# A copy of half the queries in PSUM for the shifted score products, each made by VectorE in two instructions

## The chip, the cores and the metric

The kernel runs on one core of a Trainium2 chip. The metric is the device time of one execution in microseconds (us), as the median of several runs. The engines are TensorE (PE; its weight loads are PEld), VectorE (DVE), ScalarE (ACT), GpSimd (POOL) and SyncE (SP). Each works through a list of instructions of its own, and they meet at semaphores. SBUF is the on-chip memory of all of them; PSUM is the one that TensorE writes, and VectorE and ScalarE read and write it too.

## The reference

Two layers, each with an attention and a feed-forward part. The change touches the second layer's attention, which compares each token with 16 earlier tokens at fixed distances and not with all of them:

```python
OFFSETS = [(1 << j) * tau for j in range(N_SCALES) for tau in range(N_TAPS)]
...
for off in OFFSETS:
    if off == 0:
        ks_ = k
    elif off >= N:
        ks_ = jnp.zeros_like(k)
    else:
        ks_ = _shift(k, off)
    scores.append(jnp.einsum('bhnd,bhnd->bhn', q, ks_) * scale)
scores = jnp.stack(scores, axis=-1)
scores = scores + pos_bias.T[None, :, None, :]
attn = jax.nn.softmax(scores, axis=-1)
```

There are 8 sequences of 256 tokens, 16 heads, and 8 numbers per head. The offsets below 256 are 0, 1, 2, 3, 4, 6, 8, 12, 16, 24, 32, 48, 64, 96, 128 and 192. For each the query of token n is multiplied, number by number, with the key of token n − offset, and the 8 products are added. All tensors are float32.

## The kernel before

Queries `q`, keys `kk` and values `vv` lie in SBUF with one partition for each pair of sequence and head (8 x 16 = 128), and in a partition 8 rows (the numbers of a head) of 256 tokens. An offset's product is thus one elementwise multiplication of 8 rows of w = 256 − offset tokens. I name a product, and the sum that follows it, by its width: w256 is offset 0, w64 is offset 192.

`QK_BY` deals the 16 offsets out. GpSimd makes w256, w253, w248, w232, w192 and w64 (line 1046). VectorE makes the other ten (`score_product`, line 1257), in the order w255, w252, w254, w244, w250, w224, w240, w208, w128, w160. The twelve products that are not `own` (w254, w250, w240, w128) are summed by TensorE (`score_sums`, line 1410), each by 8 matmuls with the identity, in the order of falling width, into two PSUM banks in turn. ScalarE takes each sum out (`take_sums`, line 1149). The four `own` ones VectorE adds up itself (line 1263), directly behind the product.

VectorE's products go to two buffers in turn: `prod` (w255, then the four own ones) and `xn` (w252, w244, w224, w208, w160). A product into `xn` waits until TensorE has summed the one before it there:

```python
buf = prods["dve"][k % 2]
if k >= 2 and DVE_ORDER[k - 2] in QK_SUMS:
    dve.wait_ge(qk_sum, QK_SUMS.index(DVE_ORDER[k - 2]) + 1)
```

GpSimd likewise has two buffers: w248 waits for the sum of w256, w232 for that of w253, w192 for that of w248, w64 for that of w232. Between w253 and w248 it makes the 16 inverse roots of the feed-forward part (line 1049), which wait for VectorE's `var2` (line 1270) and for which ScalarE's tanh (line 1163) waits. TensorE has other work between the sums: 16 transposes behind w252 (line 1416, waiting for the tanh), 64 matmuls of the experts behind w244 (line 1424).

When all sums are out and the four own scores have their bias (line 1173), VectorE takes the maximum over the offsets (line 1281), and the softmax and all that is left of the kernel follow.

`acc_p` is a PSUM tensor of four banks of 512 float32. Banks 2 and 3 take the score sums, banks 0 and 1 hold the transposed `bT` until ScalarE has copied it out (line 1139), and stand empty until TensorE's denominators behind the softmax.

Of the kernel before, what the change touches and what calls it, by code (L numbers as in the profile page):

```python
# [13 lines left out]
ALU = mybir.AluOpType  # L14
ACT = mybir.ActivationFunctionType
# [3 lines left out]
BATCH, SEQ, D = 8, 256, 128  # L19
# [4 lines left out]
HEADS, HD = 16, 8  # L24
# [74 lines left out]
def build(nc, a, out):  # L99
    ctx = ExitStack()  # L100
    with ctx:
# [795 lines left out]
        def layer1_block():  # L897

            att_d = nc.dram_tensor("a1_att_d", [BATCH, HEADS, HD, SEQ], F32, kind="Internal").ap()
            with ExitStack() as c:  # L900
                r = lambda n, s, dt=F32: sb(f"l1_{n}", s, dt, c=c)
                sem = lambda n: c.enter_context(nc.semaphore(f"l1_{n}"))
# [11 lines left out]
                q, kk, vv = (r(n, [P, HD, SEQ]) for n in ("q", "k", "v"))  # L914
# [17 lines left out]
                acc_p = c.enter_context(nc.psum_tensor("l1_acc", [P, 4, BANK], F32))  # L932
# [13 lines left out]
                HP = HD // 2  # L946
                acc_top = acc_p[:, 2:4, :].rearrange("p b q -> p (b q)").rearrange("p (d n) -> p d n", d=HP)
                acc_low = acc[:, HP:HD, :]
                lgj = lg[:, :, :].rearrange("p b (j d) -> p (b j) d", d=D)
                lgb = lambda n: lg[:, 2 * (n % 2):2 * (n % 2) + 2, :].rearrange("p b q -> p (b q)")  # L950

# [6 lines left out]
                    "clipped", "slot_tr", "sq2", "var2_ready", "rstd2_ready", "tanhed", "slot_tr2", "xt_out", "y_prod", "y_ready",  # L958
                    "br_ready", "bT_tr", "bT_out", "pool_prod", "dve_prod", "own_red", "qk_sum", "sum_out", "sc_in", "sc_sub", "sc_exp", "sc_ready", "m_ready", "fin_last", "sg_done"))
                (lgb_ready, exb, sum_ready, fours_ready, twos_ready, sum2_ready, den_ready, inv_ready, ct, yb_ready, yb_out, pv_prod, pv_add, pv_low,  # L960
                 att_ready, att_back, gated, proj, silu2, fin, out_stored, wout_loaded) = map(sem, (
                    "lgb_ready", "exb", "sum_ready", "fours_ready", "twos_ready", "sum2_ready", "den_ready", "inv_ready", "ct", "yb_ready", "yb_out", "pv_prod", "pv_add", "pv_low",
                    "att_ready", "att_back", "gated", "proj", "silu2", "fin", "out_stored", "wout_loaded"))

                group_of = lambda buf, g: buf[:, GT * g:GT * g + GT, :]
                over_n = lambda x: x[:, :].unsqueeze(2).broadcast_to([P, NS, SEQ])
# [23 lines left out]
                with nc.Block() as block:  # L990
# [109 lines left out]
                    def _(act):  # L1100
# [41 lines left out]
                        def take_sums(count):  # L1142

                            for _ in range(count):
                                i = taken[0]
                                s = QK_SUMS[i]
                                off, w = OFFS[s], SEQ - OFFS[s]
                                act.wait_ge(qk_sum, i + 1)
                                ins = nc.scalar.activation(sc[:, s, off:SEQ], acc_p[:, 2 + i % 2, 0:w], ACT.Identity, bias=mb[:, s:s + 1])
                                ins.then_inc(sum_out, 1)  # L1150
                                taken[0] += 1
# [4 lines left out]
                        for j in range(NPT):  # L1156
                            act.wait_ge(slot_tr, j // 4 + 1) if j % 4 == 0 else None
                            last = nc.scalar.activation(XT0[:, j, :], lgj[:, j, :], ACT.Square, accum_out=var2[:, j:j + 1])
                        last.then_inc(sq2, 1)
                        take_sums(2)  # L1160
                        act.wait_ge(rstd2_ready, 1)
                        for j in range(NPT):
# [7 lines left out]
                        for n, s in enumerate(QK_OWN):  # L1170
                            off = OFFS[s]
# [43 lines left out]
                    def _(dve):  # L1215
# [34 lines left out]
                        def score_product(k):  # L1250

                            s = DVE_ORDER[k]
                            off, w = OFFS[s], SEQ - OFFS[s]
                            buf = prods["dve"][k % 2]
                            if k >= 2 and DVE_ORDER[k - 2] in QK_SUMS:
                                dve.wait_ge(qk_sum, QK_SUMS.index(DVE_ORDER[k - 2]) + 1)
                            ins = nc.vector.tensor_tensor(buf[:, :, 0:w], q[:, :, off:SEQ], kk[:, :, 0:w], ALU.mult)  # L1257
                            if s in QK_SUMS:
                                ins.then_inc(dve_prod, 1)
                            else:  # L1260
                                n = QK_OWN.index(s)
                                link(ins)
                                nc.vector.tensor_reduce(sc[:, s, off:SEQ], buf[:, :, 0:w].rearrange("p d n -> p n d"), AX.X, ALU.add).then_inc(own_red, 1)  # L1263
                                dve.wait_ge(own_red, n + 1)

                        dve.wait_ge(qkv_back, 16 * 3 * BATCH)
                        score_product(0)
                        score_product(1)
                        dve.wait_ge(sq2, 1)
                        nc.vector.tensor_scalar(var2[:, :], var2[:, :], 1.0 / D, EPS, ALU.mult, ALU.add).then_inc(var2_ready, 1)  # L1270
                        dve.wait_ge(sc_in, 1)
                        for k in range(2, len(DVE_ORDER)):
                            score_product(k)
                        dve.wait_ge(eb_loaded, 16 * XPT)
# [219 lines left out]

        layer0_block()
        layer1_block()


# [30 lines left out]
```

## Time and profile before

| | us |
|---|---|
| median of 3 runs | 563.75 (563.45 to 564.06) |
| the profiled execution, its own time | 565.45 |
| its span, first to last instruction | 563.7 |
| TensorE busy | 450.4 (80%) |
| VectorE busy | 425.3 (75%) |
| GpSimd busy | 374.7 (66%) |
| ScalarE busy | 244.1 (43%) |

The span is the profiler's; the time holds some 1.7 us around it. Busy shares are means over stages with different limits. The stage of the score products is some 50 us of the 563.7.

### The profile page before, as it was taken

Reading aid. Unit: us, or ns where it says so; the run is one execution under the profiler, and the core shown is the slowest. Engines: PE = TensorE matmul, PEld = TensorE weight load, DVE = VectorE, ACT = ScalarE, POOL = GpSimd, SP = SyncE. Lnnn points to the kernel's source line nnn. Section 1 sums busy time; section 2 is a strip of 40 time slices with the busy share of each in tenths; the row PEclk is TensorE's granted clock in tenths of the full one; section 3 lists DMA queues with packets and bytes.
Section 4 is the critical chain, followed back from the end, with each engine's and each line's share of the span. In section 5 each row is a group of like instructions: output and inputs, shape, how many; then the busy total and the mean of one; then the engine's idle time right before and its main releaser. Section 6 shows DMA issues by size and latency. Waiting matters only on the chain.

```text
span 563.7 us, 7946 instructions
## 1 busy us (share of the span) xinstructions
PE 450.4 (80%) x2605; PEld 347.8 (62%) x2605; DVE 425.3 (75%) x707; ACT 244.1 (43%) x495; POOL 374.7 (66%) x240
## 2 busy tenths in 40 slices
PE   3945989997650586999999968988974999987592
PEld 3933767765540363554555527888963999977592
DVE  6592644573239949999999967995989778889964
ACT  2315455555353255666665654501560232330240
POOL 5007435573773017999999995950778999999207
PEclk9967979999895599999999999998987999998987
DMA  7712223411121049992000000000000000000312
GB/s 215 222 39 82 59 55 76 77 35 39 52 58 28 0 195 154 167 267 38 0 0 0 0 0 2 0 12 0 1 1 0 2 1 0 1 0 1 111 39 76
DMA packets 29189, 29.64 MB, mean 53 GB/s; under 512 B 3827, under 2 KB 24819, under 8 KB 28518
## 3 DMA queue, kind: packets, MB, share of 16 engines
q1 hardware_dynamic: 26886, 24.58, 17.8%
q0 software_dynamic: 2272, 4.66, 3.7%
q8 instruction: 18, 0.29, 0.2%
q14 instruction: 13, 0.11, 0.1%
HBM read 20.37 MB, written 8.86 MB: 52 GB/s over the span
## 4 chain that ended last, share of the span: by engine, by line
POOL 37%; DVE 10%; PE 6%; issue 5%; ACT 3%; POOLq 0%; DVEq 0%
POOL l_Z L1029 10%; POOL prod L1068 8%; POOL l_Z L1025 8%; POOL l_q L1075 5%; PE l_acc L1410 4%; DVE prod L1257 1%; DVE l_xs L1281 1%; DVE sc L1263 1%; POOL l_ew L1058 1%; POOL sc L1080 1%; DVE l_ew L1299 1%; DVE xn L1257 1%; PE l_acc L1463 1%; ACT sc L1191 1%; POOL l_ew L1060 1%
## 5 line engine op out<-in xcount | busy, mean ns | idle before, releaser
L314 POOL DMA_INDIRECT l_xg<-l_x_d,l_source x39 | 38.4, 984 | 58.6 <-PE l_lg L446 28.3
L1373 PE MATMUL l_acc<-l_Z,l_xs 128*128 128x512 f32 x128 | 63.2, 616 | 7.6 <-POOL l_Z L1029 6.9
L1025 POOL TENSOR_TENSOR l_Z<-l_Z,l_am 128x1024 f32<-128x1024 f32 x32 | 61.3, 1915 | 5.5 <-DVE g_ffn L1222 5.5
L1068 POOL TENSOR_TENSOR prod<-sc,l_v 128x2048 f32<-128x2048 f32 (+15 forms) x16 | 60.1, 3755 | 5.1 <-ACT sc L1194 3.2
L1029 POOL TENSOR_TENSOR l_Z<-l_Z,l_sr 128x1024 f32<-128x1024 f32 x32 | 61.4, 1919 | 1.5 <-DVE l_sr L1228 1.5
L1441 PE MATMUL l_lg<-xhl,ph 128*128 128x256 f32 (+1 forms) x128 | 48.8, 381 | 0.0
L1121 ACT ACTIVATE l_Z<-l_Z 128x1024 f32<-128x1024 f32 x32 | 33.9, 1060 | 26.5 <-POOL l_Z L1025 26.5
L1361 PE MATMUL l_lg<-ph,l_xth 128*128 128x512 f32 x64 | 43.2, 675 | 1.8 <-DVE g_ffn L1222 1.7
L1114 ACT ACTIVATE l_Z<-l_lg 128x1024 f32<-128x1024 f32 x32 | 32.7, 1023 | 22.4 <-PE l_lg L1364 22.4
L1219 DVE TENSOR_REDUCE l_am<-l_Z 128x32 f32<-128x1024 f32 x32 | 38.0, 1188 | 5.5 <-ACT l_Z L1114 4.7
L1373 PEld LDWEIGHTS l_acc<-l_Z,l_xs 128*128 128x128 f32 x128 | 21.7, 189 | 32.0 <-issue 20.0
L1226 DVE TENSOR_REDUCE l_sr<-l_Z 128x32 f32<-128x1024 f32 x32 | 38.7, 1209 | 2.5 <-ACT l_Z L1121 2.5
L759 DVE TENSOR_TENSOR l_fu<-l_sg,l_lg 128x256 f32<-128x256 f32 x39 | 16.3, 419 | 31.3 <-ACT l_sg L573 31.1
L1222 DVE TENSOR_REDUCE g_ffn<-l_lg 128x1024 f32 (+1 forms) x32 | 38.8, 1211 | 0.0
L1444 PE MATMUL l_lg<-l_bT,rows 128*128 128x256 bf16 (+1 forms) x128 | 36.9, 289 | 0.0
L1442 PE MATMUL l_lg<-xhl,ph 128*128 128x256 f32 (+1 forms) x128 | 36.7, 287 | 0.0
L1443 PE MATMUL l_lg<-xhl,pl 128*128 128x256 f32 (+1 forms) x128 | 36.4, 285 | 0.0
L1463 PE MATMUL l_acc<-s_att,l_Z 128*128 128x128 f32 x256 | 32.8, 294 | 3.2 <-DVE l_Z L1307 3.2
L1463 PEld LDWEIGHTS l_acc<-s_att,l_Z 128*128 128x128 f32 x256 | 32.5, 210 | 3.8 <-issue 3.6
L467 PEld LDWEIGHTS l_acc<-l_wd,l_fuT 128*128 128x128 f32 x156 | 23.1, 201 | 16.4 <-issue 14.8
L467 PE MATMUL l_acc<-l_wd,l_fuT 128*128 x156 | 26.9, 298 | 7.5 <-ACT l_fuT L579 4.4
L1075 POOL TENSOR_TENSOR l_q<-l_q,prod 128x1020 f32<-128x1020 f32 (+14 forms) x15 | 30.3, 2017 | 1.2
(296 smaller groups left out, 1287.7 us busy)
## 6 DMA issues: line engine op xcount, KB each, us to landing
l_y_d<-l_yo SPq DMA_DIRECT2D x39, 64.0 KB
a_qkv_d<-sc SPq DMA_DIRECT2D x2, 1024.0 KB, 4.8
x_res<-in_x SPq DMA_DIRECT2D x4, 256.0 KB, 3.8
sc<-in_gating SPq DMA_DIRECT2D x1, 1024.0 KB, 8.3
sc<-in_up SPq DMA_DIRECT2D x1, 1024.0 KB, 10.6
l_x_d<-xn SPq DMA_DIRECT2D x4, 256.0 KB, 6.6
prod<-in_phiT SPq DMA_DIRECT2D x1, 1024.0 KB, 4.8
a_qkv_d<-prod SPq DMA_DIRECT2D x1, 1024.0 KB, 8.8
```

What stands on the lines that cost most here:

```text
L314: nc.gpsimd.indirect_dma_start(xg[:, j % X_SLOTS, :], None, xd, bass.IndirectOffsetOnAxis(ap=source[:, j:j + 1], axis=0)).then_inc(x_got[j ...
L467: last = nc.tensor.matmul(yp, fuT[:, f, :], wd[:, bass.ds(expert[j], 1), f, :].squeeze(1), start=f == 0, stop=f == 1)
L1025: nc.gpsimd.tensor_tensor(zhalf(v), zhalf(v), over_slots(am, v), ALU.subtract).then_inc(zs, 1)
L1029: nc.gpsimd.tensor_tensor(zhalf(v), zhalf(v), over_slots(sr, v), ALU.mult).then_inc(dn, 1)
L1068: nc.gpsimd.tensor_tensor(prod[:, k, :, off:], sc[:, t:t + 1, off:].broadcast_to([P, HD, SEQ - off]), vv[:, :, 0:SEQ - off], ALU.mult).the ...
L1075: nc.gpsimd.tensor_tensor(acc_low[:, :, off:], acc_low[:, :, off:], prod[:, k, HP:HD, off:], ALU.add).then_inc(pv_low, 1)
L1222: nc.vector.tensor_reduce(bh, lg_half(v).rearrange("p (n s) -> p s n", s=SLOTS), AX.X, ALU.max).then_inc(mx, 1)
L1226: nc.vector.tensor_reduce(part_of(sr, v), zhalf(v), AX.X, ALU.add).then_inc(sm, 1)
L1361: nc.tensor.matmul(lg[:, n, :], xth[:, k, :], ph[:, sl], start=True, stop=False)
L1373: last = nc.tensor.matmul(acc_p[:, n, :], xs[:, k, :], Z[:, k, n * BANK:(n + 1) * BANK], start=False, stop=True, skip_group_check=True)
L1441: nc.tensor.matmul(dst, ph[:, sl], xh[:, tokens], start=True, stop=False)
L1463: last = nc.tensor.matmul(y_p[:, t * D:(t + 1) * D], E[k][:, jj, t * P:(t + 1) * P], Y[:, jj, :], start=jj == 0, stop=jj == NPT - 1)
```

## The change

ScalarE copies the upper four of the 8 rows of `q` to banks 0 and 1 of `acc_p` (`q_top`), behind its 16 squares and ahead of the first `take_sums`. From w254 on, VectorE makes each product in two instructions of four rows: the first reads the queries from `q_top`, the second from `q` as before. The keys come from SBUF in both, and both write SBUF. w255 and w252 stay whole. GpSimd's products are not touched.

```diff
+                q_top = acc_p[:, 0:2, :].rearrange("p b q -> p (b q)").rearrange("p (d n) -> p d n", d=HP)
...
                         last.then_inc(sq2, 1)
+                        act.wait_ge(qkv_back, 16 * 3 * BATCH)
+                        act.wait_ge(bT_out, 2)
+                        nc.scalar.activation(q_top, q[:, 0:HP, :], ACT.Copy).then_inc(q_top_ready, 1)
                         take_sums(2)
...
-                            ins = nc.vector.tensor_tensor(buf[:, :, 0:w], q[:, :, off:SEQ], kk[:, :, 0:w], ALU.mult)
+                            if k >= 2:
+                                nc.vector.tensor_tensor(buf[:, 0:HP, 0:w], q_top[:, :, off:SEQ], kk[:, 0:HP, 0:w], ALU.mult)
+                                ins = nc.vector.tensor_tensor(buf[:, HP:HD, 0:w], q[:, HP:HD, off:SEQ], kk[:, HP:HD, 0:w], ALU.mult)
+                            else:
+                                ins = nc.vector.tensor_tensor(buf[:, :, 0:w], q[:, :, off:SEQ], kk[:, :, 0:w], ALU.mult)
...
                         dve.wait_ge(sc_in, 1)
+                        dve.wait_ge(q_top_ready, 1)
                         for k in range(2, len(DVE_ORDER)):
                             score_product(k)
```

On VectorE, behind the two products that stay whole, this stood before (`l_q` is `q`, `l_k` is `kk`):

```order
370 L1270 TENSOR_SCALAR l_var<-l_var 128x16
371 L1257 TENSOR_TENSOR prod<-l_q,l_k 128x8x254
372 L1263 TENSOR_REDUCE sc<-prod 128x254
373 L1257 TENSOR_TENSOR xn<-l_q,l_k 128x8x244
374 L1257 TENSOR_TENSOR prod<-l_q,l_k 128x8x250
```

and this stands there now, with other line numbers (`l_acc` is `q_top`):

```order
370 L1278 TENSOR_SCALAR l_var<-l_var 128x16
371 L1262 TENSOR_TENSOR prod<-l_acc,l_k 128x4x254
372 L1263 TENSOR_TENSOR prod<-l_q,l_k 128x4x254
373 L1271 TENSOR_REDUCE sc<-prod 128x254
374 L1262 TENSOR_TENSOR xn<-l_acc,l_k 128x4x244
375 L1263 TENSOR_TENSOR xn<-l_q,l_k 128x4x244
376 L1262 TENSOR_TENSOR prod<-l_acc,l_k 128x4x250
377 L1263 TENSOR_TENSOR prod<-l_q,l_k 128x4x250
```

Each product of two SBUF tensors has become one that reads PSUM and SBUF and one, of half the size, that still reads two SBUF tensors; their order is otherwise as it was.

## Rows read from the trace of the kernel before

**Rows 1.** The page's part 4: the chain that ended last, by engine

```profile
POOL 37%; DVE 10%; PE 6%; issue 5%; ACT 3%; POOLq 0%; DVEq 0%
```

**Rows 2.** The chain over 344 to 420 us: start, us, what

```profile
346.06 14.01 PE l_acc L1410 x64
...
393.97 1.08 ACT sc L1173 x3
...
395.14 8.04 DVE l_xs L1281
```

**Rows 3.** Timeline of VectorE: start, us, instruction [idle before, releaser]

```profile
351.76 1.19 DVE L1270 TENSOR_SCALAR l_var<-l_var 128x16 f32<-128x16 f32 x1 [2.46 <-ACT l_Z L1158]
353.12 2.28 DVE L1257 TENSOR_TENSOR prod<-l_q,l_k 128x2032 f32<-128x2032 f32 x1 [0.17 <-PE l_acc L1410]
355.43 3.74 DVE L1263 TENSOR_REDUCE sc<-prod 128x254 f32<-128x2032 f32 x1
360.16 2.22 DVE L1257 TENSOR_TENSOR xn<-l_q,l_k 128x1952 f32<-128x1952 f32 x1 [0.99 <-PE l_acc L1410]
362.30 6.16 DVE L1257 TENSOR_TENSOR prod<-l_q,l_k 128x2000 f32<-128x2000 f32 x1
368.49 3.86 DVE L1263 TENSOR_REDUCE sc<-prod 128x250 f32<-128x2000 f32 x1
372.39 2.03 DVE L1257 TENSOR_TENSOR xn<-l_q,l_k 128x1792 f32<-128x1792 f32 x1
374.33 2.15 DVE L1257 TENSOR_TENSOR prod<-l_q,l_k 128x1920 f32<-128x1920 f32 x1
376.52 3.45 DVE L1263 TENSOR_REDUCE sc<-prod 128x240 f32<-128x1920 f32 x1
380.01 1.89 DVE L1257 TENSOR_TENSOR xn<-l_q,l_k 128x1664 f32<-128x1664 f32 x1
```

**Rows 4.** Timeline of GpSimd

```profile
353.03 2.93 POOL L1049 TENSOR_TENSOR l_rstd<-l_var,half 128x16 f32<-128x16 f32 x1
355.93 4.40 POOL L1046 TENSOR_TENSOR prod<-l_q,l_k 128x1984 f32<-128x1984 f32 x1
360.29 6.07 POOL L1046 TENSOR_TENSOR g_ffn<-l_q,l_k 128x1856 f32<-128x1856 f32 x1
366.32 5.50 POOL L1046 TENSOR_TENSOR prod<-l_q,l_k 128x1536 f32<-128x1536 f32 x1
375.94 1.68 POOL L1046 TENSOR_TENSOR g_ffn<-l_q,l_k 128x512 f32<-128x512 f32 x1 [4.12 <-PE l_acc L1410]
```

**Rows 5.** Timeline of TensorE

```profile
362.09 3.51 PE L1410 MATMUL l_acc<-prod,ident 128*128 128x248 f32 x16
...
375.69 3.19 PE L1410 MATMUL l_acc<-xn,ident 128*128 128x224 f32 x16
381.95 4.76 PE L1410 MATMUL l_acc<-xn,ident 128*128 128x208 f32 x16 [3.07 <-DVE xn L1257]
386.55 2.76 PE L1410 MATMUL l_acc<-prod,ident 128*128 128x192 f32 x16
```

**Rows 6.** Busy time in two stretches, and PEclk, the granted TensorE clock

```profile
382.00:384.00 2.00, 2.00 (x9) 1.98 (x10) 1.97 (x2) 0.00 (x0) 0.00 (x0) 0.76 0.00 0
384.00:387.00 3.00, 3.00 (x12) 2.94 (x11) 1.15 (x2) 0.25 (x1) 0.00 (x0) 0.59 0.00 0
```

**Rows 7.** Timeline of ScalarE: the first take_sums, behind the 16 squares

```profile
351.48 0.61 ACT L1149 ACTIVATE sc<-l_acc,mb 128x256 f32<-128x256 f32 x1
```

**Rows 8.** Groups by line and shape: count | busy us, mean ns | idle before

```profile
L1293 DVE TENSOR_TENSOR l_acc<-l_acc,prod 128x1000 f32<-128x1000 f32 x1 | 1.2, 1200 | 0.0
L1322 DVE TENSOR_TENSOR l_q<-l_q,l_xs 128x1024 f32<-128x1024 f32 x1 | 1.2, 1215 | 0.0
L1121 ACT ACTIVATE l_Z<-l_Z 128x1024 f32<-128x1024 f32 x32 | 33.9, 1060 | 26.5 <-POOL l_Z L1025 26.5
L283 POOL TENSOR_TENSOR l_rstd<-l_var,half 128x4 f32<-128x4 f32 x4 | 4.1, 1027 | 4.6 <-DVE l_var L653 4.6
```

More of the change, by code:

```diff
@@ L960, in layer1_block @@
                 (lgb_ready, exb, sum_ready, fours_ready, twos_ready, sum2_ready, den_ready, inv_ready, ct, yb_ready, yb_out, pv_prod, pv_add, pv_low,
-                 att_ready, att_back, gated, proj, silu2, fin, out_stored, wout_loaded) = map(sem, (
+                 att_ready, att_back, gated, proj, silu2, fin, out_stored, wout_loaded, q_top_ready) = map(sem, (
                     "lgb_ready", "exb", "sum_ready", "fours_ready", "twos_ready", "sum2_ready", "den_ready", "inv_ready", "ct", "yb_ready", "yb_out", "pv_prod", "pv_add", "pv_low",
-                    "att_ready", "att_back", "gated", "proj", "silu2", "fin", "out_stored", "wout_loaded"))
+                    "att_ready", "att_back", "gated", "proj", "silu2", "fin", "out_stored", "wout_loaded", "q_top_ready"))
                 group_of = lambda buf, g: buf[:, GT * g:GT * g + GT, :]
```

## The prediction

> **What bounds the kernel now.** I read the page's part 4 first: the largest share of the chain that ended last is GpSimd's [rows 1], most of it in other stages, so I went on to the chain of this stage [rows 2]. It runs through TensorE's first four sums (346.06 to 360.07), then wholly through VectorE until 381.9, then through TensorE's last four sums to ScalarE's bias (393.97) and VectorE's maximum at 395.14, on which all the rest waits. So what counts is when VectorE has finished product w208, for which TensorE sits idle 3.07 us [rows 5]. One microsecond there is one microsecond of the kernel, and something of TensorE's clock besides.
>
> In VectorE's timeline [rows 3] one row stands out. w250, 2000 elements, takes 6.16 us, where w254 with 2032 takes 2.28. The explanation is in GpSimd's timeline beside it [rows 4]. w232 starts at 360.29, just behind VectorE's w244 (360.16 to 362.38), and takes 6.07 us. GpSimd's w248, 1984 elements in 4.40, is 2.2 ns an element, so w232 (1856) should take 4.1: it stood still for VectorE's 2.1 us. Then w250, issued at 362.30, stands still until 366.36, where w232 ends, and ends 2.10 us later, at 368.46. GpSimd's w192, started at 366.32, ends at 371.82, 3.36 us behind w250's end; 1536 elements are 3.4. So products of two SBUF tensors on the two engines exclude one another, for the whole instruction, whoever asks first. VectorE's additions L1263 do not take part: that behind w254 (355.43 to 359.17) ran beside w248, and neither was long. A product with one operand in PSUM does not either: the 1000-element row of L1293, of the attention's accumulation, took 1.20 us in a stage full of GpSimd products, the same as L1322's two SBUF operands alone (1.215 for 1024) [rows 8].
>
> The Trainium skill, SBUF — State Buffer, section Who interferes with whom, says the same of VectorE instructions with two SBUF inputs against GpSimd instructions that read SBUF, and adds that issue order decides who blocks. The trace agrees: 6.16 us for one and 6.07 for the other. It is a rule against this change, since the lower half still has two SBUF inputs.
>
> **The change, step by step.**
>
> The copy. No row of ScalarE goes from SBUF to PSUM. The nearest is SBUF to SBUF with 1024 elements, 1.06 us [rows 8]; with bounds of 0.9 and 1.3 it runs from 351.48, where the first take_sums starts now [rows 7], to about 352.5. VectorE can't begin w254 before 353.12 [rows 3] in any case, so the new wait costs it nothing; cover is 0.5 us. The two take_sums behind it go out 1.1 us later. TensorE's third sum reuses the first one's bank, and then starts at about 353.1 instead of 352.97: 0.15 us at most, of which the transposes' wait for the tanh gives some back. The roots (L1049) took 2.93 us because w254 held them up: 353.03 to 355.96, with w254's end at 355.40. Four such roots take 1.03 alone [rows 8]. Behind an upper half that doesn't exclude them they are done at about 354.1, so the tanh is 1.8 us earlier; TensorE is busy with w252 until 360.07 and gains nothing.
>
> Splitting. A half of 1000 elements takes 1.20 and the next instruction starts 0.09 before its end (w244 to w250: 2.14 from start to start at 2.22 long), so two halves cost 2.22 where the whole costs 2.15 to 2.20. I take +0.07 a product, bounds 0 and 0.15.
>
> The lock, in the order of the program. From 353.12 w254's upper half runs to 354.3; its lower half asks at 354.25. GpSimd's w248 now follows the roots at about 354.1. Who asks first is nearly a tie, so both cases are walked.
> - GpSimd first: w248 ends at 358.5, the lower half at 359.6 (1.07: of a blocked instruction some 0.14 is already over when its turn comes, as in w250's 2.10 against 2.24). The addition ends at 363.3 (3.74). GpSimd's w232 waited behind the lower half and runs to 363.5, so both halves of w244 run free, to 365.5, just as TensorE wants them (362.09 + 3.51 = 365.6) [rows 5]. w250's upper half ends at 366.7, and its lower half asks at 366.6.
> - VectorE first: w254 ends at 355.4 as now, w248 at 359.7, w232 starts there. w244 waits for the sum of w252 as now, upper half 360.2 to 361.4, lower half blocked by w232 to 363.8, done at 364.9. w250's lower half asks at 365.9.
>
> GpSimd's w192 waits for the sum of w248, 365.6, and asks at about 365.7 to 365.9. In the first case it is ahead by 0.8 us, in the second by about 0.1. It then runs 3.4 us, to 369.2, and w250's lower half ends at **370.25**, where the whole w250 ends at 368.46 now: **+1.8 us**. The excluded time is not halved; the free half only gives GpSimd time to get in between.
>
> From there on VectorE is a chain without slack: addition 3.86, w224, w240, addition 3.45, w208 [rows 3]. Three split products add 3 x 0.07 = 0.2, and w240's lower half may wait 0.1 behind GpSimd's w64, which asks at 375.94 [rows 4]. w208 ends at 381.9 + 1.8 + 0.2 + 0.05 = 383.95: **+2.05**. w224 comes at 376.25 instead of before 375.69, so the sum of w224 ends 0.6 late, at 379.5, and is no hindrance.
>
> The clock. TensorE's idle time grows from 3.07 to 4.4 us. The sum of w208 took 4.76; at the rate of w192 (2.76 for 192 columns, the granted clock back at 1.00 for most of it) and w224 (3.19) it would be 3.0, and the granted clock was 0.76 and 0.59 in its two stretches [rows 6], between the levels 2.4 and 1.2 GHz. Wholly at 1.2 GHz it would be 5.9. So the longer pause costs 0 to 1.2 more; The present 4.76 is already 1.8 above the one and only 1.1 below the other. I take 0.25, nearer the lower bound, because the sum's end ran at 2.4 GHz again and I see no reason why that part should go.
>
> Behind it nothing changes: w160 waits for the sum of w208 as before, and its halves (0.8 each) lie beside the sum of w192.
>
> Sum: 1.8 + 0.2 + 0.05 + 0.25 = **+2.3 us**. The span of the profiled execution goes from 563.7 to 566.0, its own time from 565.45 to 567.75; the median of the runs shown lies 1.7 below the profiled time, so 563.75 + 2.3 = **566.05**.
>
> The Trainium skill, VectorE: DVE Perf Modes, section on the TRN2 errata, gives VectorE a fixed 120 cycles for a PSUM source against 58 for SBUF, at 0.96 GHz an estimate of 0.065 us for each upper half, and 0.2 for the three that count, with which the sum would be +2.5. The rows (1.200 for 1000 elements from PSUM, 1.215 for 1024 without) show nothing of it.
>
> **Rivals.**
> - *VectorE gets in ahead of w192* (faster). It needs the second case above, and w250's lower half asking before GpSimd's w192; the point is 0.1 us, at 365.8. Then w250 ends at 367.0, its addition at 370.9, w224 at 373, w240 at 375.1, its addition at 378.6. w208 must wait for the sum of w224, 375.69 + 3.19 = 378.88, and ends at 380.95. That is 0.95 earlier than now; more is not to be had from any speed of VectorE. TensorE's pause is 2.1 us, and if the clock then doesn't fall, up to 1.8 of the 4.76 comes back: −0.95 to −2.75, 561.0 to 562.8, middle 562. For it speaks the near tie at 354.2 (GpSimd's roots started 0.09 before w254 at 353.03 and still lost), against it that two ties must fall one way. **0.20.**
> - *The cost of a longer pause or of the halves is at its upper bound*: the whole sum of w208 at 1.2 GHz (+1.2 for 0.25) or halves at +0.15. +2.9 to +3.7, 566.7 to 567.5. The Trainium skill's PSUM figure would work in this direction. **0.10.**
> - *The change does nothing to the end*: if GpSimd and VectorE exchanged the port within an instruction, or w192 asked so late that only a part of its 3.4 us fell to VectorE, the gain and the loss would meet, −0.9 to +1.1 around 563.8. Rows 3 and 4 speak against an exchange within an instruction. The copy reaching past 353.12 would belong here too, at a few tenths. **0.10.**
> - My forecast, +1.8 to +2.9 (565.5 to 566.7): **0.60.**
>
> **Range and chances.** A measurement here tells about 0.2%, 1.1 us, from nothing. Slower holds the forecast and the second rival, 0.70; within 0.2% 0.10; faster 0.20. The range leaves out at most the better half of the faster case and what lies beyond the upper bound: 562.2 to 567.5. The likeliest case alone is 565.5 to 566.7.
>
> **What the profile after would show.** ScalarE's copy of about 1.06 us ending before 353. The roots about 1.1 us long, no longer 2.93. Upper halves at 1.0 to 1.2 us, never long. The lower half of w250 some 4 us long, ending near 370.2 with GpSimd's w192 unblocked at 3.4 us. TensorE's pause before w208 of 4.4 us. Most likely to be wrong is the order in which the two engines ask near 354.2 and 365.8: if the lower half of w250 is about 1 us long and w192 about 4.5, the first rival holds.

## The result, and the profile after

| | us |
|---|---|
| before, median of 7 runs | 564.06 (563.0 to 566.18) |
| changed, median of 7 runs | 568.99 (566.33 to 569.52) |
| ratio | 1.0072, 95% interval 1.0048 to 1.0096 |
| profiled execution: its time, its span | 568.99, 567.1 (before 565.45, 563.7) |

The changed kernel is slower, by about 4.1 us by the ratio and 3.4 by the spans. I had forecast +2.3 us and a range up to 567.5. The direction held; the size did not, and the median lies above the range. (The seven runs of the kernel before have a median of 564.06, 0.3 us above the 563.75 that I had counted from.)

VectorE's timeline of the changed kernel, the rows that answer to [rows 3]: start, us, instruction, and the idle time before it with its releaser.

```profile
344.92 2.28 DVE L1265 TENSOR_TENSOR prod<-l_q,l_k 128x2040 f32<-128x2040 f32 x1
...
354.35 1.21 DVE L1263 TENSOR_TENSOR prod<-l_q,l_k 128x1016 f32<-128x1016 f32 x1
...
360.39 1.17 DVE L1262 TENSOR_TENSOR xn<-l_acc,l_k 128x976 f32<-128x976 f32 x1 [1.05 <-PE l_acc L1419]
361.48 4.04 DVE L1263 TENSOR_TENSOR xn<-l_q,l_k 128x976 f32<-128x976 f32 x1
365.44 1.18 DVE L1262 TENSOR_TENSOR prod<-l_acc,l_k 128x1000 f32<-128x1000 f32 x1
366.55 3.68 DVE L1263 TENSOR_TENSOR prod<-l_q,l_k 128x1000 f32<-128x1000 f32 x1
...
382.88 1.01 DVE L1263 TENSOR_TENSOR xn<-l_q,l_k 128x832 f32<-128x832 f32 x1
...
398.44 8.00 DVE L1290 TENSOR_REDUCE l_xs<-sc 128x256 f32<-128x4352 f32 x1 [4.53 <-ACT sc L1177]
```

GpSimd's timeline, to be laid beside [rows 4]:

```profile
353.10 2.92 POOL L1050 TENSOR_TENSOR l_rstd<-l_var,half 128x16 f32<-128x16 f32 x1
...
360.36 4.13 POOL L1047 TENSOR_TENSOR g_ffn<-l_q,l_k 128x1856 f32<-128x1856 f32 x1
365.74 3.44 POOL L1047 TENSOR_TENSOR prod<-l_q,l_k 128x1536 f32<-128x1536 f32 x1 [1.25 <-PE l_acc L1419]
```

The one long product has become two long lower halves. w232 starts at 360.36, as VectorE begins w244's upper half (360.39), which does not exclude it; it runs its 4.13 us undisturbed (6.07 before), and w244's lower half stands until 364.49. w192 starts at 365.74, in w250's upper half, and the lower half stands until 369.18. In these two GpSimd no longer stands still for VectorE (its 1.25 us ahead of w192 are the wait for the sum of w248); VectorE stands still for GpSimd twice. w250 ends at 370.23 and w208 at 383.89, where I had 370.25 and 383.95.

TensorE's timeline, which answers to [rows 5], then its busy time by stretches with PEclk, the granted clock, third from the right, which answers to [rows 6]:

```profile
376.19 3.29 PE L1419 MATMUL l_acc<-xn,ident 128*128 128x224 f32 x16
383.95 5.91 PE L1419 MATMUL l_acc<-xn,ident 128*128 128x208 f32 x16 [4.47 <-DVE xn L1263]
389.65 2.97 PE L1419 MATMUL l_acc<-prod,ident 128*128 128x192 f32 x16
```

```profile
382.00:384.00 2.00, 0.05 (x1) 0.05 (x1) 2.00 (x3) 0.00 (x0) 0.00 (x0) 0.81 0.00 0
384.00:387.00 3.00, 3.00 (x9) 2.92 (x10) 2.96 (x3) 0.00 (x0) 0.00 (x0) 0.50 0.00 0
387.00:390.00 3.00, 3.00 (x11) 2.92 (x10) 0.05 (x2) 0.10 (x1) 0.00 (x0) 0.50 0.00 0
```

The sum of w208 in the kernel before, in narrower stretches than those of [rows 6]:

```profile
381.95:383.00 1.05, 1.05 (x6) 1.05 (x7) 1.05 (x1) 0.00 (x0) 0.00 (x0) 1.00 0.00 0
384.00:386.40 2.40, 2.40 (x9) 2.33 (x8) 0.97 (x1) 0.00 (x0) 0.00 (x0) 0.50 0.00 0
```

The pause is 4.47 us (3.07 before). The clock had fallen to 1.2 GHz by the time the sum of w208 began, all of it ran at that level, and a part of w192's too: 5.91 and 2.97 us for 4.76 and 2.76. Before, the first 1.05 us of the sum ran at 2.4 GHz and nearly all the rest at 1.2. Of the maximum's 3.2 us (measured from the start of w255, which takes out 0.07 us from earlier: 53.52 for 50.29 us), 1.92 are VectorE's delay to the end of w208 and 1.3 are clock: from start to start of the sums, 1.10 for that of w208 and 0.21 for that of w192.

### The profile page after: what moved, and what is told of

It is laid out like the page before. It is cut to its first block, busy times and chain, and to the rows that moved or that the text cites. A ratio compares the mean times of both kernels' runs of the same rounds, so it can differ in the third digit from the quotient of the medians.

```text
span 567.1 us, 7948 instructions
## 1 busy us (share of the span) xinstructions
PE 452.4 (80%) x2597; PEld 349.2 (62%) x2605; DVE 427.3 (75%) x715; ACT 244.7 (43%) x496; POOL 370.3 (65%) x240
## 4 chain that ended last, share of the span: by engine, by line
POOL 37%; DVE 10%; issue 5%; PE 5%; ACT 4%; POOLq 0%; DVEq 0%
POOL l_Z L1030 10%; POOL prod L1069 8%; POOL l_Z L1026 8%; POOL l_q L1076 5%; PE l_acc L1419 3%; DVE l_xs L1290 1%; DVE sc L1271 1%; POOL l_ew L1059 1%; POOL sc L1081 1%; DVE l_ew L1308 1%; DVE xn L1263 1%; PE l_acc L1472 1%; DVE prod L1263 1%; ACT l_Z L1159 1%; ACT sc L1195 1%
```

## The experiments

Every kernel's trace is measured by the same two distances from the start of w255: to the end of w208, and to the start of VectorE's maximum, at which the stage is over. They repeat better than the times, whose runs of one kernel spread over 3 us and more: two traces of the changed kernel give 38.97 twice, and 53.52 and 53.34.

| kernel | w208 made | maximum | time to before, 95% interval |
|---|---|---|---|
| before | 37.05 | 50.29 | |
| changed | 38.97 | 53.52 | 1.0048 to 1.0096 |
| changed, again | 38.97 | 53.34 | 1.0036 to 1.0080 |
| copy only | 41.23 | 54.75 | 1.0053 to 1.0116 |
| split only | 41.46 | 54.76 | 1.0056 to 1.0118 |
| SBUF half first | 39.89 | 53.85 | 1.0041 to 1.0086 |
| copy only, one sum later | 37.05 | 50.30 | 0.9995 to 1.0028 |
| changed, copy one sum later | 38.98 | 53.57 | 1.0024 to 1.0062 |
| SBUF half first, copy one sum later | 36.20 | 47.76 | 0.9947 to 0.9980 |
| changed, pause filled | 39.12 | 50.68 | 0.9991 to 1.0032 |
| before, w232 behind w244 | 36.49 | 49.73 | 0.9968 to 1.0009 |
| before, other sum order | 37.10 | 46.33 | 0.9904 to 0.9956 |
| before, both | 36.51 | 45.74 | 0.9883 to 0.9945 |
| SBUF half first, copy later, sum order | 36.21 | 45.61 | 0.9882 to 0.9944 |

**The changed kernel again.** No edit.

> The changed kernel once more, on the chip of the others. Its trace had 3.3 us in the stage (maximum at 398.44 for 395.14); the measured time differed by 4.1 us. If the stage is all, repeated rounds give +3.1 to +3.6 us; if something outside the stage adds, +4 or more, and a stage other than this one is longer in the trace.

The ratio was 1.0058, 3.3 us, against a stage that was 3.05 us longer; the rest of the trace, from the maximum on, was 168.65 us, before 168.56. So the stage is all of it, and the first measurement's 4.1 was this with its scatter.

**The copy without the split.** Every product whole again:

```diff
-                            if k >= 2:
+                            if k >= 99:
```

> The changed kernel with ScalarE's copy and VectorE's wait for it, but with every product whole and from SBUF as before. If the loss is the lower halves' wait for GpSimd (my theory), this is the kernel before: w208 done at about 381.9, VectorE's maximum starting at about 395.2, time within 0.3 us of before. Rival, that the copy or the wait for it costs (it moved TensorE's third sum by 0.26 us): the maximum 0.5 us or more later.

My theory missed by 4.5 us, and this was the run that taught most. VectorE's timeline:

```profile
357.72 6.16 DVE L1265 TENSOR_TENSOR xn<-l_q,l_k 128x1952 f32<-128x1952 f32 x1 [1.10 <-PE l_acc L1419]
363.80 5.47 DVE L1265 TENSOR_TENSOR prod<-l_q,l_k 128x2000 f32<-128x2000 f32 x1
```

TensorE's, and GpSimd's:

```profile
350.56 3.65 PE L1419 MATMUL l_acc<-g_ffn,ident 128*128 128x253 f32 x16 [0.15 <-ACT sc L1150]
```

```profile
357.69 4.13 POOL L1047 TENSOR_TENSOR g_ffn<-l_q,l_k 128x1856 f32<-128x1856 f32 x1
363.07 4.09 POOL L1047 TENSOR_TENSOR prod<-l_q,l_k 128x1536 f32<-128x1536 f32 x1 [1.25 <-PE l_acc L1419]
```

The copy (1.17 us in the changed kernel) puts off ScalarE's first take_sums, TensorE waits 0.15 us for the bank, and the sum of w252, for which w244 waits, ends that much later.

(I take the start of a row as the moment at which its instruction asks; the time that it stands still lies inside the row.) Before, w244 asked at 360.16 and w232 at 360.29 [rows 3, 4]: VectorE was ahead by 0.13 us. Now GpSimd is, by 0.03, and w244 and w250 both stand behind a GpSimd product. A delay of 0.15 us on TensorE costs 4.5 at the end.

**The copy without the split, one sum later.**

```diff
+                        take_sums(1)
                         act.wait_ge(qkv_back, 16 * 3 * BATCH)
                         act.wait_ge(bT_out, 2)
                         nc.scalar.activation(q_top, q[:, 0:HP, :], ACT.Copy).then_inc(q_top_ready, 1)
-                        take_sums(2)
+                        take_sums(1)
```

> Copy without split again, but with the copy behind the first of the two sums that ScalarE takes out, not ahead of it. Theory: the copy cost 4.5 us in the stage only because it held TensorE's third sum up by 0.15 us, so that VectorE's w244 asked after GpSimd's w232. Moved, w244 asks first again: w244 2.2 us long, w250 6.1, the maximum 50.3 us behind the start of w255 as before (54.8 with the copy ahead), time within 0.5 us of before. Rival, that the copy costs by itself (traffic, the occupied banks): still near 54.8, some 4 us slower.

As expected: 37.05 and 50.30, before's values to 0.01 us. The copy, its PSUM banks and VectorE's wait cost nothing; its place did.

**The split without the copy.** Both halves read `q`:

```diff
-                                nc.vector.tensor_tensor(buf[:, 0:HP, 0:w], q_top[:, :, off:SEQ], kk[:, 0:HP, 0:w], ALU.mult)
+                                nc.vector.tensor_tensor(buf[:, 0:HP, 0:w], q[:, 0:HP, off:SEQ], kk[:, 0:HP, 0:w], ALU.mult)
```

> Products split in two, but both halves read the queries from SBUF; no copy. Theory (each instruction with two SBUF inputs asks for the port anew, and GpSimd gets in between): w244's second half waits for w232 to about 365.4, and w250's first half for w192 to about 369.9; w250 ends near 372, w208 near 385.7, the maximum at 399.5 to 400.5, time 4 to 5.5 us over before. Rival, that reading PSUM is what costs: no later than before, maximum near 395.5.

VectorE's timeline shows the walk as forecast, the second half of w244 behind w232 and the first half of w250 behind w192:

```profile
361.04 5.09 DVE L1260 TENSOR_TENSOR xn<-l_q,l_k 128x976 f32<-128x976 f32 x1
366.05 4.42 DVE L1259 TENSOR_TENSOR prod<-l_q,l_k 128x1000 f32<-128x1000 f32 x1
```

A cut in a product is a place where GpSimd gets in, with or without PSUM. The halves from PSUM are no cause: without them it is 1.2 us worse still (the maximum at 54.76, 399.35 in the trace, a little under the 399.5 to 400.5 that I had put).

**The changed kernel with the copy one sum later.** The move of the copy shown above, on the changed kernel.

> The changed kernel, with the copy behind the first sum taken out. Theory: the split loses by its own: w244's upper half does not ask for the port, so w232 starts whatever the copy does and w250's lower half still waits for w192. Maximum 53 to 53.5 us behind the start of w255 (before 50.3, changed 53.5), time +3 us. Rival, that the early copy is the whole loss: 50.3 or less.

53.57: the early copy is not what cost the changed kernel. It and the split each let w232 in ahead of w244's SBUF work, so their losses (4.5 and 3.3) do not add. With the copy early, the split is even the better of the two, 53.5 against 54.75.

**The SBUF half first.** The two lines in the other order:

```diff
+                                nc.vector.tensor_tensor(buf[:, HP:HD, 0:w], q[:, HP:HD, off:SEQ], kk[:, HP:HD, 0:w], ALU.mult)
-                                nc.vector.tensor_tensor(buf[:, 0:HP, 0:w], q_top[:, :, off:SEQ], kk[:, 0:HP, 0:w], ALU.mult)
+                                ins = nc.vector.tensor_tensor(buf[:, 0:HP, 0:w], q_top[:, :, off:SEQ], kk[:, 0:HP, 0:w], ALU.mult)
-                                ins = nc.vector.tensor_tensor(buf[:, HP:HD, 0:w], q[:, HP:HD, off:SEQ], kk[:, HP:HD, 0:w], ALU.mult)
```

> The changed kernel with the two halves in the other order, the SBUF half first, the PSUM half second. Theory: what counts is who asks first. If w244's SBUF half asks ahead of GpSimd's w232 (VectorE 360.39, GpSimd 360.36 in the changed kernel, a tie), w244 ends at 362.5, w250's SBUF half waits only to 365.5, w250 ends at 367.7 and w208 at 381.3, the maximum at about 394.5, 0.6 us faster than before. If GpSimd asks first, w250 ends near 371.4, w208 at 385, the maximum at 399.5. Rival, that halves cost by themselves: like the changed kernel, 398.4, in either order.

With the copy early, GpSimd asks first (360.17, VectorE 360.20), and w244 is 5.12 us long. w208 is made at 39.89, 0.9 us later than in the changed kernel, but the maximum, 53.85, is only 0.3 later: the sum of w208 took 5.48 and not 5.91, that of w192 2.76 and not 2.97. So it began at 398.56 in the trace, not at the 399.5 of this branch. By the end alone the rival, which had 398.4, could not be told from the theory; w244's row tells them apart. With the copy one sum later as well, the tie falls the other way:

> The changed kernel with the SBUF half first and the copy behind the first sum taken out. Theory: the SBUF half of w244 asks 0.1 us before w232 and gets the port; w232 then ends 1.1 us earlier than before, the SBUF half of w250 waits only to it: w244 2.3 us, w250's SBUF half about 4.1 us, the maximum 48.5 to 49.8 us behind the start of w255, 0.5 to 1.8 us faster than before. Rival: halves lose whatever their order, 52 or more.

VectorE's timeline of that kernel, and TensorE's:

```profile
358.95 1.20 DVE L1263 TENSOR_TENSOR xn<-l_q,l_k 128x976 f32<-128x976 f32 x1 [0.88 <-PE l_acc L1420]
...
361.17 4.04 DVE L1263 TENSOR_TENSOR prod<-l_q,l_k 128x1000 f32<-128x1000 f32 x1
...
391.40 8.03 DVE L1291 TENSOR_REDUCE l_xs<-sc 128x256 f32<-128x4352 f32 x1 [4.37 <-ACT sc L1178]
```

```profile
379.89 3.08 PE L1420 MATMUL l_acc<-xn,ident 128*128 128x208 f32 x16 [2.21 <-DVE xn L1264]
```

w244's SBUF half asks 0.13 ahead of w232 and is 1.20 us long, w208 is made at 36.20, and after a pause of 2.21 us TensorE sums it in 3.08 at 2.4 GHz. The stage is 2.5 us shorter than before (I had put at most 1.8), and the kernel faster, 0.9963. It is the size that my first rival had put on VectorE's getting in first (−0.95 to −2.75), reached by another way. So the idea of the change works if the half that needs the port asks first. From the maximum on this trace has 170.30 us for 168.56, with a granted clock of 0.57 and 0.92 for 0.66 and 1.00 in two stretches of 10 us, from 30 us behind the maximum's start. That is no price of the shorter stage: split-only, whose stage is 4.5 us longer than before, has 170.15 and 0.56 and 0.92. What decides it was not tested.

**The pause filled.** The changed kernel, with nine matmuls more on TensorE ahead of its wait for w208, into the bank that the sum then overwrites. For this, each sum waits for its bank first and for its product second; the two waits stood the other way round:

```diff
-                                pe.wait_ge(pool_prod if by == "pool" else dve_prod, n + 1)
                                 if i >= 2:
                                     pe.wait_ge(sum_out, i - 1)
+                                if s == QK_DVE[4]:
+                                    for _ in range(9):
+                                        nc.tensor.matmul(acc_p[:, 2 + i % 2, 0:SEQ], ident[:, :], gate[:, 0:SEQ], start=True, stop=True)
                                 pe.wait_ge(pool_prod if by == "pool" else dve_prod, n + 1)
```

> The changed kernel with 9 more matmuls on TensorE in its pause ahead of the sum of w208 (into the bank which that sum then overwrites), some 4.0 of the 4.5 us; the result is not touched. Theory: 1.3 us of the loss, and 1.8 us of the time before, is the clock that falls in the pause. With the pause filled the sum of w208 takes 3.0 us instead of 5.9 and that of w192 2.76 instead of 2.97: maximum 50.3 to 50.6 us behind the start of w255, 3 us faster than the changed kernel, the same as before. Rival, that the sum is slow for another reason (PSUM traffic of VectorE's upper halves): 5.9 stays.

TensorE's timeline; L1419 are the added matmuls, in two rows each:

```profile
378.02 4.05 PE L1419 MATMUL l_acc<-xnT,ident 128*128 128x256 f32 x18
382.73 3.08 PE L1422 MATMUL l_acc<-xn,ident 128*128 128x208 f32 x16 [0.67 <-DVE xn L1263]
385.65 2.76 PE L1422 MATMUL l_acc<-prod,ident 128*128 128x192 f32 x16
```

w208 is made as late as in the changed kernel (39.12), but the maximum stands at 50.68: 2.8 us come back by useless work alone. That is 5.91 − 3.08 = 2.83 for the sum of w208 and 0.21 for that of w192, less some 0.2 by which w208's sum starts later. Of the 2.83, 1.15 are what the change had added; the other 1.68 (4.76 − 3.08) the kernel before paid too. So the part of the loss that is the clock's is shown by itself: it is no traffic of VectorE's halves, which are the same here.

**One wait on the kernel before.** GpSimd's w232 waits until VectorE has made w244:

```diff
+                            if n == 3:
+                                pool.wait_ge(dve_prod, 3)
```

> The kernel before, whole products from SBUF and no copy, with one wait more: GpSimd's w232 waits until VectorE has made w244. Theory: w250 then asks ahead of w232 and is 2.2 us long, not 6.2; w208 is no longer held by VectorE but by the sum of w224, and ends 36.0 us behind the start of w255 (before 37.05). TensorE's pause is 2.1 us, its clock stays up, the maximum starts at 47.4 to 47.8 (before 50.3): 2.5 us faster, by a wait alone. Rival, that the port was not the cause of w250's 6 us: no change.

A miss, of the same kind as the change's own. w250 is 2.23 us long and ends at 19.69 instead of 23.61. But GpSimd's w192 now starts at 367.35, and w224, which must wait for the sum of w244 until 367.85, asks half a microsecond behind it, as VectorE's timeline shows:

```profile
361.17 2.23 DVE L1259 TENSOR_TENSOR prod<-l_q,l_k 128x2000 f32<-128x2000 f32 x1
...
367.85 4.84 DVE L1259 TENSOR_TENSOR xn<-l_q,l_k 128x1792 f32<-128x1792 f32 x1 [0.73 <-PE l_acc L1412]
```

Of 3.9 us gained at w250, 0.56 are left at w208, and the time is not distinguishable from before.

**TensorE's order.** The last four sums as w192, w208, w64, w160 instead of by falling width:

```diff
+QK_SUMS = QK_SUMS[:8] + [QK_SUMS[9], QK_SUMS[8], QK_SUMS[11], QK_SUMS[10]]
```

> The kernel before with TensorE's last four sums in the order w192, w208, w64, w160. Theory: GpSimd's w192 and w64 are ready long before, so w192's sum fills the pause that stood ahead of w208's, the clock stays up, and w64's covers the product w160. Maximum at 46.0 to 46.5 us behind the start of w255, for 50.3: 4 us faster. Rival, that VectorE's chain to the last product sets the end: 1 us or less.

> The kernel before with both: w232 behind VectorE's w244, and the sum order w192, w208, w64, w160. Theory: with w192's sum in between, TensorE is busy until 36.8, and w208 made at 36.0 instead of 37.05 is worth 0.3 us only. Maximum at 45.7 to 46.0, 4.4 us faster than before.

> The changed kernel with the copy behind the first sum, the SBUF halves first, and the sum order w192, w208, w64, w160. Theory: as with the other two edits on the kernel before, TensorE is now the limit of the stage, and the copy in PSUM buys nothing over them: maximum at 45.7 to 46.1, within 0.3 us of that. Rival, that PSUM operands free more than the order does: below 45.5.

TensorE's timeline with the order alone:

```profile
377.51 2.76 PE L1411 MATMUL l_acc<-prod,ident 128*128 128x192 f32 x16
380.79 3.08 PE L1411 MATMUL l_acc<-xn,ident 128*128 128x208 f32 x16 [0.52 <-DVE xn L1258]
383.71 1.89 PE L1411 MATMUL l_acc<-g_ffn,ident 128*128 128x64 f32 x16
385.53 2.44 PE L1411 MATMUL l_acc<-xn,ident 128*128 128x160 f32 x16
```

VectorE makes w208 no earlier than before (37.10), and still the maximum stands at 46.33 for 50.29: 1.68 of the 3.96 us are the clock, as the sum of w208 takes 3.08 for 4.76, the rest is ready work done in the pause. With the wait for w232 as well it is 45.74, and with the halves from PSUM instead of that wait 45.61, 0.13 apart. Both beat the kernel before and the changed one: 560.33 and 560.91 us beside 565.0 for the kernel before, with ratios of 0.9914 and 0.9913. Once TensorE has its ready work first, VectorE's speed is worth 0.6 to 0.7 us of the stage, and the queries in PSUM no more than one wait.

## Why the prediction was wrong

**The step that failed is the clock's term.** I had "I take 0.25, nearer the lower bound, because the sum's end ran at 2.4 GHz again and I see no reason why that part should go." Measured: +1.15 for the sum of w208 and +0.21 for w192's, 1.3 us, above even the upper bound of 1.2. The reason that I gave misread [rows 6]. It was not the sum's end that ran at 2.4 GHz but its first 1.05 us (the narrower stretches above: 1.00, then 0.50 to 386.4, with the sum over at 386.71), and that was the part to lose, as the clock can be down before the first matmul: it was 0.50 through the whole of the sum now. The filled pause shows that nothing else was in it. The pause's growth (4.4 forecast, 4.47 measured) was right; its price was not.

My bounds, 0 to 1.2, were given for w208's sum alone, and its 1.15 lies inside them; w192's 0.21 stood in no term. It did not repeat: in the second trace of the changed kernel the two sums take 5.89 and 2.78, and the clock costs 1.13 in all. Nor does the price grow with the pause, as the traces side by side show, in us:

| trace | pause ahead of w208's sum | sum of w208 | sum of w192 |
|---|---|---|---|
| SBUF half first, copy one sum later | 2.21 | 3.08 | 2.76 |
| before, w232 behind w244 | 2.52 | 4.76 | 2.77 |
| before | 3.07 | 4.76 | 2.76 |
| SBUF half first | 4.28 | 5.48 | 2.76 |
| changed, copy one sum later | 4.46 | 5.91 | 3.00 |
| changed | 4.47 | 5.91 | 2.97 |
| changed, again | 4.50 | 5.89 | 2.78 |
| copy only | 5.18 | 5.04 | 2.77 |
| split only | 5.33 | 4.82 | 2.76 |

In the last six the clock was at 1.2 GHz when the sum began, and in three of them (SBUF half first, copy only, split only) it came back before the sum's end. Behind the two longest pauses the clock cost 0.28 and 0.06 us more than before, near my 0.25; in these two TensorE also stands still ahead of earlier sums (0.94 and 0.61 us before those of w244 and w224 in copy only, 0.78 before that of w224 in split only). What decides when it comes back no run here was made to show; that stays open.

**The product chain** held to about 0.1 us: +1.8 us at w250 (measured 1.70), +2.05 at w208 (1.92), the halves at 1.0 to 1.2 us, w240's lower half held up 0.2 by w64 (0.1 forecast). The copy's 1.06 was 1.17. The reason given, that a free half only lets GpSimd in, is what split-only and the two orders of the halves show.

**The explanation of the roots was wrong.** I read L1049's 2.93 us as time spent behind w254 and expected 1.1. It took 2.92 in the changed kernel too, beside a lower half of w254 that was not held up either (1.21 at 354.35). The four-element row [rows 8] was no price for 16. So w248 did not start at 354.1 and my first case did not exist; the second one ran, with w232 starting later (360.36, not 359.7) and thus w192 ahead of w250's lower half by 0.8 us and not 0.1. The near tie on which I gave the faster rival 0.20 was not near. Both cases led to the same sum, and this luck hid the error.

**The copy's place.** I had its delay of TensorE's third sum right (0.15 us) and priced it at nothing. In the changed kernel it was worth nothing (53.57 without it), though not because the tanh came earlier, which it did not: TensorE's 0.23 us of waiting for the tanh before took it up. But I had not looked at what that delay does to w244 against w232, 0.13 us apart in [rows 3, 4]; with whole products it is 4.5 us.

**The range.** Its upper end, 567.5, is 3.7 us above 563.75, and was made of the same clock bound and dearer halves. The ratio's 4.1 us lie above it; the second measurement's 3.3 us would have lain within it, near its edge. A bound for the clock that took in w192's sum would have reached further.

The Trainium skill's figure for PSUM sources (VectorE: DVE Perf Modes, the TRN2 errata) gave an estimate of 0.065 us more for each half from PSUM: 976 elements took 1.17 from PSUM and, unhindered, 1.20 from SBUF. The measurement shows no such cost. The Trainium skill's rule on the shared port (SBUF — State Buffer, Who interferes with whom), that issue order and not the kind of operation decides who blocks, is borne out by the products' rows above: the same SBUF half of w244 is 1.20 us or 5.12 as it asks 0.13 ahead of GpSimd or 0.03 behind. The roots' row (L1050) is another matter: they started 0.09 ahead of w254 before [rows 3, 4], and w254 was not held up (2.28 us).

## What to carry to other kernels

Where two engines exclude one another, ask who asks first at each meeting, to a tenth of a microsecond, and what a shift of a tenth would flip: cutting a long instruction in two hands the other engine a place to get in, unless the part that needs the shared thing comes first and asks first. When a wait of TensorE's grows, carry a range from no extra cost to all the work behind it at 1.2 GHz, and do not pick the low end for want of a reason (here it came to 0.06 to 1.35 us); and before making the late producer faster see whether other work is ready for the pause; here one line of order was worth 4 us, and on top of it all that was done to the products 0.6 to 0.7.

## What the runs showed of the hardware

- A GpSimd operation of 16 elements (L1050, inverse roots) takes 2.92 us and leaves VectorE's SBUF products alone while it runs: w254's lower half took 1.21 beside it. Its span in the profile is not time in which it excludes anyone.
- A product of w250 takes 1.18 us for the half with PSUM queries, 1.19 for the half from SBUF where nobody is in the way, and 2.23 whole.
- The sum of w208 (8 matmuls) took 3.08 us at 2.4 GHz, 5.91 at 1.2 GHz and 4.76 where the clock fell a microsecond into it. Nine matmuls of useless work, 4.05 us in a pause, kept it at 3.08.
- The price of a pause in TensorE's clock is not told by its length: 4.47 us of pause left 5.91 for the sum, 5.33 us left 4.82.
